# Transfers for later stages issued in the layer normalisations' blocks, and a six-buffer expert ring with a quarter of the shared expert moved behind it

## The chip, the cores and the metric

The kernel runs on one core of a Trainium2 chip. The metric is the device time in microseconds of one execution. Three runs of the kernel before are given, with their median; one further execution was taken with the hardware profiler, and all rows below are of that one. TensorE (PE) does the matrix products, VectorE (DVE) and ScalarE (ACT) the elementwise work, GpSimd (POOL) small vector work and the indirect transfers, SyncE (SP) issues most of the other transfers.

## The reference

Four layers, each a cross-attention and a feed-forward network on 1024 tokens of width 256, with a residual stream `x` and a scalar gate for each step:

```python
x = x + tanh(g_xattn[l]) * Ll_xattn_ref(_layernorm(x), ctx_2048, ...)
x = x + tanh(g_ffn[l])   * Ll_ffn_ref(_layernorm(x), ...)
```

The feed-forward networks that the change touches are these. Layer 1 has one network of 704 inner columns. Layer 2 has 16 experts, four of them for each token, and a shared expert of 352 inner columns. Layer 3 has 8 experts of 512 inner columns, one for each token, and a shared expert of 512:

```python
logits = x @ router_w.T
top_vals, top_idx = jax.lax.top_k(logits, 1)
scores = full(-inf).at[arange(T)[:, None], top_idx].set(top_vals); scores = sigmoid(scores)
xr = x[None] * scores.T[:, :, None]
gate, up = split(einsum('eth,ehf->etf', xr, gate_up_proj), 2)
routed = einsum('etf,efh->eth', up * silu(gate), down_proj).sum(axis=0)
shared = silu(x @ shared_gate_w) * (x @ shared_up_w) @ shared_down_w
return shared + routed
```

## The kernel before

The eight steps run one after the other. Tokens are eight tiles of 128. The work of each step is cut into blocks (`nc.Block()`): in a block each engine has its own instruction stream, synchronised by semaphores, and at the end of a block all engines meet before the next block begins. An attention and the feed-forward step ahead of it share a stage; at the end of a stage one more block clears the semaphores (L96).

**Layer normalisation** (`layernorm`, L203) is one block: statistics on DVE, the power on POOL, half of the rows normalised by ACT and half by DVE, transposes on PE. SP has nothing to do in it.

**Transfers for later stages** have blocks of their own. `Loads` (L1802) issues a list of weights half on SP (L1811) and half on ACT (L1816); its `finish` (L1819) is a block that only waits for them. `FfnWeights` (L266) issues the first two chunks of a feed-forward's weights on SP (L278, L279) in a block. So a stage begins with one to three blocks that only issue transfers, and then comes the layer normalisation. In `ffn2` (L1323) the weights of the following attention are issued by `meanwhile` (two blocks, L1807 and L1932) between the experts and the shared expert.

**The shared expert of layer 3** runs in `ffn` (L284), four chunks of 128 inner columns in a loop. Beside it POOL (`scatter`, L947 on) scatters the tokens, scaled by their score, to expert slots in DRAM, reads all slots back with one transfer (`xg`, L955), and fetches the weights of the first three slot tiles.

**The experts of layer 3** (`sparse_ffn`, L919) work on 15 slot tiles of 128 tokens, in slot order; which expert a tile belongs to is known only at run time (`widx`), so POOL fetches its weights (1.5 MiB) by an indirect transfer. One block transposes `xg` (L970). The next is a loop of five passes of three tiles (`unroll` 3, with three weight buffers): PE does the products P(m) of tile m (32 matmuls, L1018), then the output products O(m-1) of the tile before (8 matmuls, L1027); POOL fetches the weights of tile m when O(m-3) is done (L943); SP writes each output tile to DRAM (L1064) and at the end waits for the writes (`y_out`). A third block gathers the rows back to token order (POOL, L1078) and adds them to `acc` (DVE, L1089). `add_gated` (L391) adds `acc` times the gate to the residual (L398).

**The experts of layer 2** (`experts2`, L1213) are unrolled, 16 of them; SP waits for `y_out` at the end of their block. Then `shared_ffn` (L1123) runs four chunks of the shared expert beside the gather (POOL, L1353), and after each chunk DVE adds the gathered rows of two token tiles to `acc` (`combine`, L1364).

**The attention of layer 3** ends with a pipeline of 32 units on DVE (L2365 to L2298): `quantise(n)` rounds the output of unit n to fp8, PE projects it (`output`, L2129), and `add_out(n)` adds the projection to the residual. `add_out(i - 4)` stands ahead of `quantise(i - 3)` in every iteration.

Of the kernel before, what the change touches and what calls it, by code (L numbers as in the profile page):

```python
# [202 lines left out]
def layernorm(c, src, dst, dstT, eps=1e-5, clear=None):  # L203
# [3 lines left out]
    with ExitStack() as st:  # L207
# [4 lines left out]
        with nc.Block() as block:  # L212
            @block.vector
# [51 lines left out]
class FfnWeights:  # L265

    def __init__(self, c, st, gu, dn, f):
# [5 lines left out]
        with c.nc.Block() as block:  # L274
            @block.sync
            def _(sp):
                for b in range(2):
                    sp.dma_start(self.wgu[:, b], gu[b]).then_inc(self.gu_in[b], 16)  # L278
                    sp.dma_start(self.wd[:, b], dn[b]).then_inc(self.dn_in[b], 16)  # L279
# [630 lines left out]
def ffn1(c):  # L910
# [10 lines left out]
def sparse_ffn(c, name, chunks, f, choices, tiles, unroll, put, get, widx, weight, shared, acc, slots_zeroed):  # L921

    nc, d = c.nc, c.dram  # L930
    rows = tiles * P
    xs, ys = d[name + "_slots"], d[name + "_outs"]
    wgu, wdn = chunks * KC * 2 * f, chunks * HID
    with ExitStack() as st:
        scattered, x_in, y_out = (c.sem(st, n) for n in ("scattered", "x_in", "y_out"))
        with ExitStack() as inner:
            xg = c.sb(inner, "xg", [P, tiles, HID])
            xgT = c.sb(inner, "xgT", [P, KC, rows])
            w = c.sb(inner, "w", [P, unroll, wgu + wdn])
            w_in = [c.sem(st, f"w_in{u}") for u in range(unroll)]  # L940

            def fetch(m):
                nc.gpsimd.indirect_dma_start(  # L943
                    w[:, m % unroll, :], None, d[name + "_w"][:, :],
                    bass.IndirectOffsetOnAxis(ap=widx[:, m:m + 1], axis=0)).then_inc(w_in[m % unroll], 16)

            def scatter(pool):  # L947
                pool.wait_ge(slots_zeroed, 16)
                for t in range(NT):
                    for k in range(choices):  # L950
                        nc.gpsimd.indirect_dma_start(
                            xs[:, :], bass.IndirectOffsetOnAxis(ap=put[:, t, k:k + 1], axis=0), c.norm[:, t, :],
                            None).then_inc(scattered, 16)
                pool.wait_ge(scattered, 16 * NT * choices)
                pool.dma_start(xg[:], xs[0:rows].rearrange("(t p) d -> p t d", p=P)).then_inc(x_in, 16)  # L955
                for m in range(unroll):
                    fetch(m)
                pool.wait_ge(x_in, 16)

            ffn(c, shared, c.xT, acc, beside=scatter)  # L960
            turned, stored = c.sem(st, "turned"), c.sem(st, "stored")
            with nc.Block() as block:
                groups = [(g, min(g + 4, tiles)) for g in range(0, tiles, 4)]

                @block.tensor
                def _(pe):
                    for n, (lo, hi) in enumerate(groups):
                        for k in range(KC):
                            for t in range(lo, hi):
                                last = nc.tensor.transpose(c.psum[:, 2 * n + k, (t - lo) * P:(t - lo + 1) * P],  # L970
                                                           xg[:, t, k * P:(k + 1) * P], c.ident[:])
                            last.then_inc(turned, 1)

                @block.scalar
                def _(act):
                    for n, (lo, hi) in enumerate(groups):
                        act.wait_ge(turned, 2 * n + 1)
                        nc.scalar.activation(xgT[:, 0, lo * P:hi * P], c.psum[:, 2 * n, 0:(hi - lo) * P],
                                             ACT.Copy).then_inc(stored, 1)

                @block.vector
                def _(dve):
                    for n, (lo, hi) in enumerate(groups):
                        dve.wait_ge(turned, 2 * n + 2)
                        nc.vector.tensor_copy(xgT[:, 1, lo * P:hi * P], c.psum[:, 2 * n + 1, 0:(hi - lo) * P]
                                              ).then_inc(stored, 1)
            sg = c.sb(inner, "silu", [f, unroll, chunks, P])
            hT = c.sb(inner, "hT", [f, unroll, chunks, P])
            products, silu_done, h_done, outputs, y_stored = (c.sem(st, n) for n in (
                "products", "silu_done", "h_done", "outputs", "y_stored"))  # L990

            wide = 2 * chunks * P > 512

            def gates(u):
                return c.psum[0:f, u, 0:chunks * P]

            def ups(u):
                return c.psum[0:f, u + unroll, 0:chunks * P] if wide else c.psum[0:f, u, chunks * P:2 * chunks * P]

            with nc.Block() as block:
                @block.gpsimd
                def _(pool):
                    for m in range(unroll, tiles):
                        pool.wait_ge(outputs, m - unroll + 1)
                        fetch(m)

                @block.tensor
                def _(pe):
                    def products_of(i, u):  # L1010
                        m = unroll * i + u
                        pe.wait_ge(w_in[u], 16 * (i + 1))
                        wait(pe, y_stored, m - unroll + 1)
                        for side in range(2):
                            for n in range(chunks):
                                for k in range(KC):
                                    at = (n * KC + k) * 2 * f + side * f
                                    last = nc.tensor.matmul((ups if side else gates)(u)[:, n * P:(n + 1) * P],  # L1018
                                                            w[:, u, at:at + f], xgT[:, k, bass.ds(m * P, P)],
                                                            start=k == 0, stop=k == KC - 1)  # L1020
                        last.then_inc(products, 1)

                    def output(i, u):
                        m = unroll * i + u
                        pe.wait_ge(h_done, m + 1)
                        for n in range(chunks):
                            last = nc.tensor.matmul(c.psum[:, u, 0:HID], hT[:, u, n, :],  # L1027
                                                    w[0:f, u, wgu + n * HID:wgu + (n + 1) * HID], start=n == 0,
                                                    stop=n == chunks - 1)
                        last.then_inc(outputs, 1)  # L1030

                    run_tiles(pe, delayed("G", "D", unroll), {"G": products_of, "D": output}, count=tiles // unroll)

                @block.scalar
                def _(act):
                    def silu(i, u):
                        m = unroll * i + u
                        act.wait_ge(products, m + 1)
                        nc.scalar.activation(sg[:, u].rearrange("p n t -> p (n t)"), gates(u), ACT.Silu
                                             ).then_inc(silu_done, 1)  # L1040
# [899 lines left out]
def attn3(c, before):  # L1940
# [3 lines left out]
    with ExitStack() as st:  # L1944
# [18 lines left out]
        if not begun:  # L1963
            fetch()
# [1050 lines left out]
```

## Time and profile before

| | us |
|---|---|
| median of 3 runs | 1847.94 |
| lowest and highest run | 1841.0 and 1854.17 |
| profiled execution, its time | 1843.67 |
| profiled execution, its span | 1841.9 |
| PE, DVE, ACT, POOL busy in it | 1439.1, 1063.7, 716.5, 526.0 |
| mean granted TensorE clock | 0.849 of full |

The span runs from the first to the last instruction that the profiler saw. PE is busy in 78% of it, but the share is a mean over eight steps. The chain of work that ended last holds one instruction only, so where the time goes is read from the timeline of each place that the change touches.

### The profile page before, as it was taken

What the parts mean: (1) busy time and instruction counts of PE and PEld (TensorE: products, weight loads), DVE (VectorE), ACT (ScalarE), POOL (GpSimd) and SP (SyncE); (2) the same over time, 40 slices, a digit from 0 to 9 for tenths busy, and PEclk for the clock granted to TensorE, in tenths of its full rate; (3) what the DMA queues carried; (4) which work ended last, traced back from release to release, by engine and by line L of the source; (5) the groups of instructions that cost most, each with busy time, mean ns of one, the idle gap of its engine ahead of it and who ended that gap; (6) DMA issues with size and microseconds to landing.
All of it is one profiled execution on the core that took longest, in us unless ns stands there. A gap on an engine that the chain in (4) does not pass through costs nothing. (4 is left out here: it accounts for less than half of the span.)

```text
span 1841.9 us, 24566 instructions
## 1 busy us (share of the span) xinstructions
PE 1439.1 (78%) x8078; PEld 989.0 (54%) x8078; DVE 1063.7 (58%) x2546; ACT 716.5 (39%) x1398; POOL 526.0 (29%) x756
## 2 busy tenths in 40 slices
PE   4899983699998759747776378478889999948784
PEld 2666653355555535523333275245777778844773
DVE  3676754322223243588886633778899888843212
ACT  2454531111110311178886121266666767611100
POOL 1121110000000000101111134377788888712012
PEclk9899986799999869875555588779899999968997
DMA  5000000333321011039999354111100100014363
GB/s 195 1 0 0 0 0 22 83 100 80 99 81 40 1 52 34 1 71 183 183 187 156 143 184 127 40 47 35 58 24 24 32 16 1 1 60 185 118 253 128
DMA packets 182059, 140.29 MB, mean 76 GB/s; under 512 B 143084, under 2 KB 161356, under 8 KB 179660
## 3 DMA queue, kind: packets, MB, share of 16 engines
q1 hardware_dynamic: 173436, 101.08, 22.8%
q0 software_dynamic: 5728, 33.95, 5.3%
q10 hardware_dynamic: 2800, 4.06, 0.6%
q8 instruction: 51, 0.84, 0.2%
q14 instruction: 44, 0.36, 0.1%
HBM read 94.09 MB, written 9.31 MB: 56 GB/s over the span
## 5 line engine op out<-in xcount | busy, mean ns | idle before, releaser
L2275 POOL TENSOR_SCALAR qs<-qs,neg_mean,rstdh 128x128 f32<-128x128 f32 x384 | 215.9, 576 | 3.4
L853 PE MATMUL psum<-xT,wgu 128*128 128x512 f32 x384 | 175.0, 599 | 5.0 <-DMA wd<-in_L_dn 5.0
L237 POOL TENSOR_TENSOR rstd<-ve,mhalf 128x4 f32<-128x4 f32 x20 | 20.5, 1026 | 546.5 <-DVE ve L225 546.5
L2858 DVE TENSOR_REDUCE m<-psum 128x1 f32<-128x1024 f32 x128 | 151.4, 1219 | 28.8 <-PE psum L2782 27.0
L2828 ACT ACTIVATE pi<-psum,nb,sq 128x1024 uint16<-128x1024 f32 x128 | 153.0, 1200 | 21.6 <-POOL nb L2846 20.8
L886 DVE TENSOR_TENSOR hT<-psum,silu 128x512 f32<-128x512 f32 x48 | 33.2, 691 | 186.7 <-ACT silu L876 186.7
L177 PE MATMUL psum<-ident,norm 128*128 128x128 f32 x144 | 34.4, 425 | 108.6 <-ACT norm L252 88.4
L853 PEld LDWEIGHTS psum<-xT,wgu 128*128 128x128 f32 x384 | 73.8, 193 | 78.7 <-issue 70.9
L876 ACT ACTIVATE silu<-psum 128x512 f32<-128x512 f32 x48 | 28.7, 597 | 220.8 <-PE psum L853 220.8
L2782 PE MATMUL psum<-kT,qT 64*128 64x512 bf16 x256 | 76.9, 599 | 30.3 <-ACT pi L2828 27.5
L1779 POOL TENSOR_TENSOR rstdh<-veh,mhalf 128x4 f32<-128x4 f32 x40 | 40.3, 1007 | 182.1 <-DVE veh L1688 182.1
L2271 POOL TENSOR_TENSOR rstdh<-veh,mhalf 128x12 f32<-128x12 f32 x32 | 74.0, 2311 | 63.6 <-DVE veh L2336 63.6
L864 PE MATMUL psum<-wd,hT 128*128 128x256 f32 x384 | 90.8, 379 | 0.4 <-DVE hT L891 0.4
L2846 POOL TENSOR_SCALAR nb<-m,less 128x1 f32<-128x1 f32 x128 | 33.8, 264 | 199.5 <-DVE m L2858 199.5
L864 PEld LDWEIGHTS psum<-wd,hT 128*128 128x128 f32 x384 | 72.9, 190 | 30.7 <-issue 22.5
L177 PEld LDWEIGHTS psum<-ident,norm 128*128 128x128 f32 x144 | 25.1, 212 | 118.0 <-ACT norm L252 96.6
L2322 DVE BATCH_NORM_STATS2 st<-qs 128x6 f32<-128x128 f32 x384 | 80.1, 275 | 14.3 <-ACT qs L2161 14.3
L2792 PEld LDWEIGHTS psum<-v,pT 128*128 128x128 bf16 x1024 | 37.3, 106 | 84.2 <-DMA pT<-pi 60.6
L326 PE MATMUL psum<-xT,wgu 128*128 128x512 f32 x160 | 74.7, 622 | 8.1 <-DVEq L358 8.1
L2129 PE MATMUL psum<-wp,attnT 128*128 128x256 f32 x512 | 76.6, 306 | 4.2 <-DVE attnT L2298 4.2
L2078 PE MATMUL psum<-wq,xq 128*128 128x512 f32 x256 | 70.9, 420 | 10.3 <-DVE xq L2298 10.0
L2129 PEld LDWEIGHTS psum<-wp,attnT 128*128 128x128 f32 x512 | 69.6, 204 | 13.5 <-issue 11.6
(372 smaller groups left out, 3229.1 us busy)
## 6 DMA issues: line engine op xcount, KB each, us to landing
experts<-in_L_w SPq DMA_DIRECT2D x16, 608.0 KB, 6.3
wgu<-in_L_gu SPq DMA_DIRECT2D x30, 256.0 KB, 2.7
by_row<-L_comb SPq DMA_DIRECT2D x16, 384.0 KB, 4.4
by_row<-L_comb SPq DMA_DIRECT2D x16, 256.0 KB, 4.7
raw<-in_L_wproj SPq DMA_DIRECT2D x8, 512.0 KB, 3.6
L_outs<-xg SPq DMA_DIRECT2D x31, 128.0 KB, 1.8
wd<-in_L_dn SPq DMA_DIRECT2D x24, 128.0 KB, 2.5
L_wq<-in_L_wq SPq DMA_DIRECT2D x1, 2048.0 KB, 20.9
```

Source lines behind the costliest of these rows:

```text
L177: last = c.nc.tensor.transpose(c.psum[:, t // 2, k * 256 + t % 2 * P:k * 256 + t % 2 * P + P], src[:, t, k * P:(k + 1) * P], c.ident[:])
L326: last = nc.tensor.matmul(c.psum[0:f, 2 * half + u, :], wgu[:, b, k, u * f:(u + 1) * f], xT[:, k, half * HALF:(half + 1) * HALF], start=k ...
L853: last = nc.tensor.matmul(c.psum[:, 2 * half + side, :], wgu[:, u, k, side * P:(side + 1) * P], c.xT[:, k, half * HALF:(half + 1) * HALF], ...
L864: last = nc.tensor.matmul(c.psum[:, 4 + 2 * half + q // 2, q % 2 * HID:(q % 2 + 1) * HID], hT[:, half, q * P:(q + 1) * P], wd[:, u, :], st ...
L2078: last = nc.tensor.matmul(ps[:, bank, :], xq[:, XQ[s], k, tile], w_[:, low, k, :], start=k == 0 and low == 0, stop=k == KC - 1 and low == 1)
L2129: last = nc.tensor.matmul(ps[:, bank, 0:HID], attnT[:, h, :], weights.wp[:, x % 2, low, h, :], start=h == 0 and low == 0, stop=h == 7 and ...
L2271: chain.after(g.tensor_tensor(rstd[:, n % 2, :], ve[:, n % 2, :], mhalf[:], ALU.pow))
L2275: last = g.tensor_scalar(part, part, neg_mean[:, n % 2, col:col + 1], rstd[:, n % 2, col:col + 1], ALU.add, ALU.mult)
L2322: chain.add(g.bn_stats(st6[:, 4 * ((1, 2, 0)[j]) + h, :], qs[:, slot(n, (1, 2, 0)[j]), h * HD:(h + 1) * HD]))
L2782: last = nc.tensor.matmul(c.psum[:, 2 * ((i * H + h) % 3) + f, :], qT[rows, int(h % 2 != f), h // 2, i * P:(i + 1) * P], kT[rows, h, :], s ...
L2828: nc.scalar.activation(pi[:, h % RING2, :], c.psum[:, 2 * ((i * H + h) % 3):2 * ((i * H + h) % 3) + 2, :].rearrange("p b n -> p (b n)"), A ...
L2858: g.tensor_reduce(m[:, h:h + 1], c.psum[:, 2 * ((i * H + h) % 3):2 * ((i * H + h) % 3) + 2, :], XY, ALU.max).then_inc(max_ready, 1)
```

## The change

It does the following.

- `layernorm` takes a function `transfers`, which is SP's stream in its block. The blocks of `Loads`, `FfnWeights`, `finish` and the slot clearing are gone: their transfers, all on SP now, and their waits stand in SP's stream of a layer normalisation. In the first attention the transfers still have a block of their own (`begin`), and one transfer that had a second block is in the same list.
- In `ffn2` the last attention's weights are issued by SP in the block of `shared_ffn`, ahead of its own; POOL, ahead of its gather, waits for `y_out`, and not SP at the end of `experts2`. `combine` scales the weights by the gate once, adds to the residual, and adds the gated `acc` before the last two token tiles; `add_gated` is gone there.
- `ffn3` runs chunks 0 to 2 of the shared expert with `shared_ffn` beside the scatter, which now issues six fetches; then `experts3`, unrolled over 15 tiles, with the transposes in the same block, six weight buffers (the fetch of tile m follows O(m-6)), two signals per tile so that the silu starts after the gates' products; then chunk 3 of the shared expert beside the gather.
- In the last attention, for the iterations after the last new unit, `quantise(i - 3)` stands ahead of `add_out(i - 4)`, and its wait for the projection before stands at its last operation.

```diff
-def layernorm(c, src, dst, dstT, eps=1e-5, clear=None):
+def layernorm(c, src, dst, dstT, eps=1e-5, clear=None, transfers=None, zeros=None):
...
         with nc.Block() as block:
+            if transfers is not None:
+                block.sync(transfers)
...
             def _(pool):
+                if zeros is not None:
+                    nc.gpsimd.memset(zeros[0][:], 0.0).then_inc(zeros[1], 1)
...
-def ffn0(c):
+def ffn0(c, loads):
...
-        layernorm(c, c.resid, c.norm, c.xT)
+        layernorm(c, c.resid, c.norm, c.xT, transfers=loads.issue)
...
-        loads = Loads(c, [(down_s, c.dram["L1_ffn_down_s"].partition_broadcast(P))])
         early = FfnWeights(c, st, c.dram["L1_gu"], c.dram["L1_dn"], P)
-        layernorm(c, c.resid, c.norm, c.xT, clear=acc)
-        loads.finish()
+        def transfers(sp):
+            early.issue(sp)
+            sp.dma_start(down_s[:], c.dram["L1_ffn_down_s"].partition_broadcast(P)).then_inc(scale_in, 16)
+            loads.issue(sp)
+            sp.wait_ge(scale_in, 16)
+
+        layernorm(c, c.resid, c.norm, c.xT, clear=acc, transfers=transfers)
...
+class Experts3:
+    TILES, RING, F, CHUNKS = (TOK + 8 * (P - 1)) // P, 6, 128, 4
...
+def experts3(c, experts, xg, y_out):
...
+            def _(pool):
+                for m in range(experts.RING, T):
+                    pool.wait_ge(outputs, m - experts.RING + 1)
+                    experts.fetch(c, m)
...
+                def products_of(m):
+                    b = m % experts.RING
+                    pe.wait_ge(experts.w_in[b], 16 * (m // experts.RING + 1))
+                    if m < 4:
+                        pe.wait_ge(stored, 3 if m < 2 else 4)
+                        pe.wait_ge(copied, 3 if m < 2 else 4)
+                    wait(pe, y_stored, m - 3)
...
+                for m in range(T + 1):
+                    if m < T:
+                        products_of(m)
+                    if m >= 1:
+                        output(m - 1)
...
-                sp.wait_ge(y_out, 16 * E)
...
-        with nc.Block() as block:
-            @block.sync
-            def _(sp):
-                for m in range(2):
-                    experts.load(c, sp, m)
-        layernorm(c, c.resid, c.norm, c.xT, clear=acc)
+        def transfers(sp):
+            early.issue(sp)
+            for m in range(2):
+                experts.load(c, sp, m)
+
+        layernorm(c, c.resid, c.norm, c.xT, clear=acc, transfers=transfers)
...
-        experts2(c, experts, rows_out, token_of, y_out)
-        if meanwhile is not None:
-            meanwhile()
+        experts2(c, experts, rows_out, token_of, xg, y_out)
 
         def gather(pool):
+            pool.wait_ge(y_out, 16 * experts.COUNT)
...
+            if j == 3:
+                chain.after(nc.vector.scalar_tensor_tensor(out=c.resid[:], in0=acc[:], scalar=c.gate[:, 6:7],
+                                                           in1=c.resid[:], op0=ALU.mult, op1=ALU.add))
...
-        shared_ffn(c, early, c.xT, acc, 0, 4, beside=gather, combine=combine)
-        add_gated(c, acc, 6)
+        shared_ffn(c, early, c.xT, acc, 0, 4, beside=gather, combine=combine, transfers=fetch)
...
+        layernorm(c, c.resid, c.norm, c.xT, clear=acc, transfers=transfers, zeros=(zeros, cleared))
+        router3(c, put, experts.widx, tiles)
...
+            for m in range(experts.RING):
+                experts.fetch(c, m)
+            pool.wait_ge(x_in, 16)
+
+        shared_ffn(c, early, c.xT, acc, 0, 3, beside=scatter)
+        experts3(c, experts, xg, y_out)
...
+        shared_ffn(c, early, c.xT, acc, 3, 4, beside=gather, combine=combine)
...
-                    wait(dve, f_ready, n)
...
-                    round_fp8(attnT[:].rearrange("p h n -> p (h n)"), at, big, a_ready)
+                    round_fp8(attnT[:].rearrange("p h n -> p (h n)"), at, big, a_ready, (f_ready, n))
...
-                    if live(i - 4):
+                    if i <= NS and live(i - 4):
                         add_out(i - 4)
                     if live(i - 3):
                         quantise(i - 3)
                         quantised += 1
+                    if i > NS and live(i - 4):
+                        add_out(i - 4)
```

## Rows read from the trace of the kernel before

**Rows 1.** The page's first line.
```profile
span 1841.9 us, 24566 instructions
```
**Rows 2.** Timeline, expert loop: start us, us, engine line op [idle before <-releaser]
```profile
1715.22 7.38 PE L1018 MATMUL psum<-xgT,w 128*128 128x128 f32 x64 [0.92 <-PEq L962]
...
1722.44 1.89 PE L1027 MATMUL psum<-w,hT 128*128 128x256 f32 x8
...
1724.17 1.05 PE L1018 MATMUL psum<-xgT,w 128*128 128x128 f32 x8
...
1762.86 1.38 PE L1018 MATMUL psum<-xgT,w 128*128 x10 [2.22 <-DMA w<-in_L_w,widx]
```
**Rows 3.** Busy time in a stretch (last: PEclk, DMA share, GB/s); fetches' landing, first issue.
```profile
1681.00:1694.00 13.00, 13.00 (x40) 7.22 (x39) 4.65 (x7) 3.07 (x4) 0.99 (x2) 1.00 1.02 395
...
DMA to landing us min/median/max: 7.1/7.7/19.0
...
1678.79 1.02 POOL L943 DMA_INDIRECT w<-in_L_w,widx  x1 [0.30 <-issue]
```
**Rows 4.** Timeline, layer 3's shared expert, fourth chunk, and the transposes.
```profile
1698.70 7.03 PE L326 MATMUL psum<-xT,wgu 128*128 128x512 f32 x16
...
1709.22 1.29 DVE L379 TENSOR_TENSOR acc<-psum,acc 128x512 f32<-128x512 f32 x2 [0.44 <-PE psum L336]
...
1710.84 1.39 PE L970 MATMUL psum<-ident,xg 128*128 128x128 f32 x11 [1.65 <-PEq L299]
```
**Rows 5.** Timeline, from the last expert tile to the end.
```profile
1817.13 0.42 DVE L1055 COPY xg<-psum 128x256 f32<-128x256 f32 x1 [1.20 <-PE psum L1027]
...
1820.52 0.95 POOL L1078 DMA_INDIRECT back<-L_outs,put  x1 [17.59 <-PEq L1073]
...
1823.29 0.42 DVE L1089 TENSOR_TENSOR acc<-back,acc 128x256 f32<-128x256 f32 x1 [5.74 <-DMA back<-L_outs,put]
...
1833.08 2.35 DVE L398 SCALAR_TENSOR_TENSOR resid<-acc,gate,resid 128x2048 f32<-128x2048 f32 x1 [0.53 <-PEq L1073]
```
**Rows 6.** Timeline, from layer 3's attention to its layer normalisation.
```profile
1631.33 0.31 POOL L1105 MEMSET zeros<- 128x256 f32 x1 [26.16 <-POOLq L96]
...
1638.20 1.40 DVE L219 BATCH_NORM_STATS2 stats<-resid 128x6 f32<-128x256 f32 x4 [8.32 <-PEq L274]
```
**Rows 7.** Timeline, the last unit of layer 3's attention.
```profile
1617.79 2.17 ACT L2188 ACTIVATE norm<-psum,smooth_inv 128x128 bf16<-128x128 f32 x8 [2.18 <-PE psum L2116]
...
1622.23 0.42 DVE L2359 TENSOR_SCALAR norm<-norm 128x1024 bf16<-128x1024 bf16 x1
...
1624.33 1.22 DVE L2298 TENSOR_TENSOR attnT<-norm 128x1024 fp32r<-128x1024 bf16 x1
```
**Rows 8.** Timeline, first transfers and first statistics of layers 0, 1 and 2.
```profile
283.72 0.43 DVE L219 BATCH_NORM_STATS2 stats<-resid 128x6 f32<-128x256 f32 x1 [3.72 <-PEq L1807]
...
666.64 0.36 SPq L1811 DMA_DIRECT2D L_wq<-in_L_wq  x1
...
673.06 1.08 DVE L219 BATCH_NORM_STATS2 stats<-resid 128x6 f32<-128x256 f32 x3 [7.40 <-PEq L274]
...
683.77 6.65 PE L326 MATMUL psum<-xT,wgu 128*128 128x512 f32 x11 [1.72 <-DVEq L358]
...
1014.17 0.36 SPq L278 DMA_DIRECT2D wgu<-in_L2s_gu  x1
...
1017.57 1.41 DVE L219 BATCH_NORM_STATS2 stats<-resid 128x6 f32<-128x256 f32 x4 [4.78 <-PEq L1333]
```
**Rows 9.** Timeline, layer 2's shared expert, gather and gated add.
```profile
1125.63 2.83 PE L1154 MATMUL psum<-xT,wgu 128*88 128x512 f32 x3 [8.63 <-PEq L1932]
1126.22 0.94 POOL L1353 DMA_INDIRECT back<-L_outs,get  x1 [40.59 <-POOLq L1932]
...
1165.52 0.95 POOL L1353 DMA_INDIRECT back<-L_outs,get  x1 [0.30 <-issue]
...
1175.78 2.35 DVE L398 SCALAR_TENSOR_TENSOR resid<-acc,gate,resid 128x2048 f32<-128x2048 f32 x1 [0.54 <-PEq L1133]
```
**Rows 10.** Waits of SP's queue: us in total, times, longest us.
```profile
SPq L1819 <- PEq L1819: 2.0, 6, 0.6
```

More of the change, by code:

```diff
@@ L273, in __init__, with issue @@
         self.wd = c.sb(st, "wd", [f, 2, dn.shape[2]])
-        with c.nc.Block() as block:
-            @block.sync
-            def _(sp):
-                for b in range(2):
-                    sp.dma_start(self.wgu[:, b], gu[b]).then_inc(self.gu_in[b], 16)
-                    sp.dma_start(self.wd[:, b], dn[b]).then_inc(self.dn_in[b], 16)
+    def issue(self, sp):
+        for b in range(2):
+            sp.dma_start(self.wgu[:, b], self.gu[b]).then_inc(self.gu_in[b], 16)
+            sp.dma_start(self.wd[:, b], self.dn[b]).then_inc(self.dn_in[b], 16)
 def ffn(c, early, xT, acc, scaled=False, beside=None):
@@ L1097, in clear_slots, with __init__, fetch @@
-def clear_slots(c, st, name, tiles):
-    nc = c.nc
-    zeros = c.sb(st, "zeros", [P, HID])
-    cleared, slots_zeroed = c.sem(st, "cleared"), c.sem(st, "slots_zeroed")
-    with nc.Block() as block:
-        @block.gpsimd
-        def _(pool):
-            nc.gpsimd.memset(zeros[:], 0.0).then_inc(cleared, 1)
-        @block.sync
-        def _(sp):
-            sp.wait_ge(cleared, 1)
-            sp.dma_start(c.dram[name + "_slots"][0:tiles * P].rearrange("(t p) d -> p t d", p=P),
-                         zeros[:].unsqueeze(1).to_broadcast([P, tiles, HID])).then_inc(slots_zeroed, 16)
-    return slots_zeroed
+class Experts3:
+    TILES, RING, F, CHUNKS = (TOK + 8 * (P - 1)) // P, 6, 128, 4
+    GU, DN = CHUNKS * KC * 2 * F, CHUNKS * HID
+    def __init__(self, c, st):
+        self.w = c.sb(st, "experts", [P, self.RING, self.GU + self.DN])
+        self.w_in = [c.sem(st, f"expert_in{b}") for b in range(self.RING)]
+        self.widx = c.sb(st, "widx", [P, self.TILES], U32)
+    def fetch(self, c, m):
+        b = m % self.RING
+        c.nc.gpsimd.indirect_dma_start(self.w[:, b, :], None, c.dram["L3_w"][:, :],
+                                       bass.IndirectOffsetOnAxis(ap=self.widx[:, m:m + 1], axis=0)
+                                       ).then_inc(self.w_in[b], 16)
@@ L1120, in delayed, with shared_ffn @@
     return steps
-def shared_ffn(c, early, xT, acc, first, last, beside=None, combine=None):
+def shared_ffn(c, early, xT, acc, first, last, beside=None, combine=None, transfers=None):
     nc, gu, dn, f, wgu, wd, gu_in, dn_in = c.nc, early.gu, early.dn, early.f, early.wgu, early.wd, early.gu_in, early.dn_in
@@ L1138, in _ @@
             def _(sp):
+                if transfers is not None:
+                    transfers(sp)
                 for n, j in enumerate(chunks):
@@ L1805, in __init__, with issue, wait, begin @@
         self.c, self.waits = c, waits
-        self.sp_in, self.act_in = c.sem(None, "sp_in"), c.sem(None, "act_in")
-        with c.nc.Block() as block:
-            @block.sync
-            def _(sp):
-                for buf, src in waits[0::2]:
-                    sp.dma_start(buf[:], src).then_inc(self.sp_in, 16)
-            @block.scalar
-            def _(act):
-                for buf, src in waits[1::2]:
-                    act.dma_start(buf[:], src).then_inc(self.act_in, 16)
-    def finish(self):
+        self.landed = c.sem(None, "landed")
+    def issue(self, sp):
+        for buf, src in self.waits:
+            sp.dma_start(buf[:], src).then_inc(self.landed, 16)
+    def wait(self, sp):
+        sp.wait_ge(self.landed, 16 * len(self.waits))
+    def begin(self):
+        self.act_landed = self.c.sem(None, "act_landed")
         with self.c.nc.Block() as block:
@@ L1853, in attn0 @@
         w.append((mask[64:128], c.dram["mask"]))
+        w.append((c.router, c.dram["L0_router"]))
         loads = Loads(c, w)
[L1855 removed]
+        loads.begin()
         if before is not None:
             before(c)
[L1858 to L1859 removed]
+        layernorm(c, c.resid, c.norm, c.xT, transfers=loads.wait_both)
         qT = c.sb(st, "qT", [P, 2, NH, SEQ])
@@ L1929, in load_kv, with begin @@
             sp.dma_start(self.kv[:, n], c.dram["L3_wkvx"][:, :, at:at + 512]).then_inc(self.kv_in, 16)
-    def begin(self, c):
-        with c.nc.Block() as block:
-            @block.sync
-            def _(sp):
-                for n in range(2):
-                    self.load(c, sp, n)
-                self.load_kv(c, sp, 0)
+    def begin(self, c, sp):
+        for n in range(2):
+            self.load(c, sp, n)
+        self.load_kv(c, sp, 0)
 def attn3(c, before):
@@ L1954, in attn3, with fetch @@
         weights = Attn3Weights(c, st)
-        begun = []
-        def fetch():
-            begun.append(Loads(c, w))
-            weights.begin(c)
-        if before is not None:
-            before(c, fetch)
-        if not begun:
-            fetch()
+        loads = Loads(c, w)
+        def fetch(sp):
+            loads.issue(sp)
+            weights.begin(c, sp)
+        before(c, fetch)
         weights.allocate(c, st)
         layernorm(c, c.resid, c.norm, None)
-        layernorm(c, c.norm, c.norm, c.xT)
-        begun[0].finish()
+        layernorm(c, c.norm, c.norm, c.xT, transfers=loads.wait)
         units, pieces, number = weights.UNITS, weights.pieces, weights.number
@@ L2297, in round_fp8 @@
                     chain.after(g.tensor_tensor(at, at, magnitude, ALU.add))
+                    if read is not None:
+                        wait(dve, *read)
                     g.tensor_tensor(out, at, magnitude, ALU.subtract).then_inc(ready, 1)
@@ L2424, in attn1 @@
         loads = Loads(c, w)
-        if before is not None:
-            before(c)
-        layernorm(c, c.resid, c.norm, c.xT)
-        loads.finish()
+        before(c, loads)
+        layernorm(c, c.resid, c.norm, c.xT, transfers=loads.wait)
         qT = c.sb(st, "qT", [P, 2, TOK])
@@ L2608, in attn2 @@
         loads = Loads(c, w)
-        if before is not None:
-            before(c)
-        layernorm(c, c.resid, c.norm, c.xT)
-        loads.finish()
+        before(c, loads)
+        layernorm(c, c.resid, c.norm, c.xT, transfers=loads.wait)
         qT = c.sb(st, "qT", [P, 2, H // 2, TOK], BF16)
```

289 lines of the change are left out of this document (123 added, 166 removed).

## Prediction

> **What bounds the kernel now.** First the page: the profiled span is 1841.9 us [rows 1], the execution's own time 1843.67, so 1.8 us lie around the span. The busy shares don't say what this change is worth, since it touches eight short places; so I read the timeline of each place, and asked which engine's start waits for what there.
>
> In layer 3's expert loop a pair P(m), O(m) costs 5.34 us of PE: two P lie between 1715.22 and 1722.44, so P = 3.61, and O(0) between 1722.44 and 1724.17, so O = 1.73 [rows 2]. The fetch of tile m starts after O(m-3); with the delayed output only one pair lies between it and P(m), and a fetch lands after 7.7 us [rows 3]. So each tile lacks about 7.7 - 5.34 = 2.4 us, and the row of one wait says 2.22 for the weights [rows 2]. The loop is bound by a latency: with several fetches and the slot read in flight the queue moved 395 GB/s while PE was busy for 13.00 of 13.00 us at granted clock 1.00, the 2.4 GHz level [rows 3]. Ahead of the layer normalisations the rows show DVE idle until blocks of issues are over [rows 6, 8]; between layer 2's experts and its shared expert PE is idle for 8.63 us [rows 9].
>
> **The change part by part** (gains in us).
>
> *Experts of layer 3.* With six buffers four pairs, 21.4 us, lie between O(m-6) and P(m), against 7.7 for the landing: 13.7 to spare. Supply: 1.573 MB per 5.34 us is 295 GB/s, below the 395 measured. The first six fetches follow each other on POOL from 1678.79 on [rows 3]; at 395 GB/s a fetch takes 4.0 us, so six and the slot read (1.97 MB, 5.0 us) are in near 1708, and P(3) starts only some 16 us after P(0), near 1720. So no wait is left: 15 x 5.34 + 0.42 for the last copy = 80.5 instead of 102.3 (1715.22 to 1817.13 + 0.42 [rows 2, 5]): 21.8. Transposes to P(0) took 1715.22 - 1710.84 = 4.38 [rows 4], of which 0.92 is the block boundary [rows 2]; it goes, the copies stay: 0.6 (bounds 0 and 0.92). Sum **22.4**. If PE must still wait for products' readers, 19; the early silu signal makes that unlikely.
>
> *The moved quarter.* The first block loses its fourth chunk. Alone that chunk lasts from 1698.70 to 1709.22 + 1.29, 11.81 [rows 4]; it begins while the third chunk's adds still run (1.29 and a wait of some 0.2), so 10.3 go. The slot read was issued ahead of the first fetch at 1678.79 and drains in the 395 GB/s stretch [rows 3], so the block doesn't wait for it instead (bound: some 2 us). At the end the chunk comes back: from the last copy 0.33 (SP's last issue) + 0.5 (boundary, as the 0.53 ahead of the last operation [rows 5]) + 11.81 + 2.35 (the gated `acc`, one big operation) + 8 adds at 0.42 and about 0.1 of chaining, 4.1, + what followed the last operation, 1841.9 - (1833.08 + 2.35) = 6.47 [rows 1, 5]: 25.6. Before it was 1841.9 - 1817.55 = 24.35: 1.2 lost. The gather hides under it: its start is at most 1820.52 - 1817.55 = 2.97 after the copy, seven more at 1.27 [rows 9], landing 2.77 [rows 5], so 14.6 against 15.0 when the adds begin. Net **9.1**; bounds 6 and 11.
>
> *Layer 3's start.* POOL's memset stood at 1631.33, the statistics at 1638.20 [rows 6]; now both start with the block: **6.9**. The zeros are written under the normalisation and router, long before the scatter.
>
> *End of the last attention.* The last quantisation stands behind an addition that waits for PE. Its input is there when ACT ends, 1617.79 + 2.17 = 1619.96, and it began at 1622.23 [rows 7]: **2.3**. Its four operations ahead of the projection wait take 2.10 to 1624.33 [rows 7], so the only operation that still needs the projection comes at 1622.06 or later, about when that is done; at worst 0.2 late.
>
> *Starts of layers 0, 1, 2.* Before the statistics lay 673.06 - 666.64 = 6.42 (layer 1), 1017.57 - 1014.17 = 3.40 (layer 2), and 3.72 idle in layer 0, of which one boundary of some 1.2 stays [rows 8]: 6.42 + 3.40 + 2.5 = **12.3**. What they did moves to SP, in blocks in which SP was free. Layer 1 has most: 14 transfers. At 0.36 each [rows 8] and some 0.1 between, 6.5 us, in a normalisation that lasts 10.7 (673.06 to 683.77 [rows 8]): covered. Nothing is queued behind them on SP but the block's end; the weights of the first chunk are the first to be issued.
>
> *Layer 2's shared expert.* PE was done at 1125.63 - 8.63 = 1117.0 and can start after one boundary, some 1.3: 7.3. The first three matmuls took 2.83 / 3 = 0.94 each [rows 9], against 7.03 / 16 = 0.44 in a warm chunk [rows 4]. That is the lower level, 1.2 GHz, after an idle stretch; a short gap should leave five of them quick: 2.5, or nothing. The moved `add_gated` saves 0.54 of boundary, but its 2.35 comes back ahead of the last adds, plus a scaling of the weights. The gather can become the end: 32 issues at (1165.52 - 1126.22) / 31 = 1.268 [rows 9], from about 1120 (the outputs' landing, on POOL now), last start 1159.3, landed 2.77 later at 1162.1; the big operation ends near 1163.7. So PE decides, narrowly. **9.5**, bounds 3 and 12.
>
> The Trainium skill speaks against this overlap: by "SBUF — State Buffer", section "Who interferes with whom", a VectorE instruction with two SBUF inputs and a GpSimd instruction that reads SBUF exclude each other for their whole length. *By rows:* in the kernel before, the gather ran beside such adds too, and its last issue stood 0.30 behind the one ahead of it, for "issue" and not for DVE [rows 9]. By the rule taken at its fullest, 24 adds of 0.42, 10 us, would delay the gather and the sum would be 6.4 smaller, 58.3; I keep the row.
>
> *Finish blocks.* Five go. SP's queue sat 2.0 / 6 = 0.33 us in each such boundary [rows 10]; with entering it about 0.45: **2.2**.
>
> Sum: 22.4 + 9.1 + 6.9 + 2.3 + 12.3 + 9.5 + 2.2 = **64.7**. 1843.67 - 64.7 = 1779.0 for a profiled execution; the median of the runs lies 4.3 above the profiled one, so 1783.
>
> **The rivals.**
>
> *Fetches stay slow.* If six queued fetches gave no more than one at a time, 1.573 MB in 7.7 us is 204 GB/s. Fifteen fetches from 1678.79 [rows 3] would end near 1678.8 + 15 x 7.7 = 1794; P(14) would start there instead of 14 x 5.34 = 75 us after P(0) (1715.22 - 10.3 - 0.6 = 1704.3), near 1779: 15 late, 12 to 24 as the slot read and the writes share in it, 1795 to 1807. Against it: 395 GB/s [rows 3]; but that stretch held the slot read, which is no indirect transfer.
>
> *SP's issues stretch.* In layer 3's start five issues and their boundaries took 6.87 [rows 6], up to 1.37 each. At that price layer 1's 14 take 19.2 against 10.7 of cover: 8.5 later, and 1791. Against it: the 0.36 of the single issues [rows 8].
>
> *GpSimd excluded by VectorE* (the mechanism above): gathers 6.4 late, 1789. Against it: the 0.30 [rows 9].
>
> *Slower than before.* The unrolled expert stage issues 600 small matmuls with no long pause. If TensorE were granted the 1.2 GHz level there, a pair would cost twice 5.34 and the stage 80 us more, +15 net: 1858. It decides from about 64.7 / 80 = 80% of the stage at the lower level. Against it: clock 1.00 with PE fully busy [rows 3].
>
> **How the numbers follow.** Forecast 0.75, slow fetches 0.12, stretched issues 0.08, exclusion 0.03, lower clock 0.02. Predicted: 1783. Its own range: the terms at their poor ends (19, 6, 5.9, 1, 9, 3, 1.7) give 46, at their good ends 72; not all fall one way, so 52 to 72 and the scatter of the runs: 1768 to 1797. All but a third of the slow fetches, 0.04, and the clock, 0.02, lie below 1803; a tenth of the forecast is left to the sides, so the range is 1767 to 1803. About 1% is what a measurement of this kernel can tell from no change; 1% below is 1829, and all cases but the lower clock lie below it: faster 0.96, same 0.02, slower 0.02 (the clock, in part or whole, and an unforeseen wait).
>
> **What would show it.** Right: P starts every 5.3 us in layer 3 and no wait for `in_L_w`; statistics directly after each stage's boundary; PE in layer 2's shared expert about 1.3 after the experts, its first matmuls near 0.44; the last quantisation 2.3 earlier against ACT's end; in the last block, adds that wait for the chunk and not for `back`. Wrong: waits of PE for the weights from tile 6 on; SP's issues outlasting ACT's last store in a layer normalisation; a gather pitch well above 1.27; granted clock under 1.00 in the expert stage.

## The result, and the profile after

| | before | after |
|---|---|---|
| median of four runs each, us | 1847.12 | 1797.15 |
| lowest and highest run, us | 1841.0 and 1854.17 | 1793.08 and 1806.42 |
| profiled span, us | 1841.9 | 1793.5 |
| mean granted TensorE clock | 0.849 | 0.858 |

The ratio of the runs is 0.9756, with a 95% interval of 0.9726 to 0.9786. The kernel is faster by 50 us; 64.7 were forecast. The span fell by 48.4.

The timeline of layer 3's feed-forward in the changed kernel (start us, us, engine line op out<-in xcount [idle before <-releaser]):

```profile
1633.85 9.13 PE L1091 MATMUL psum<-xT,wgu 128*128 128x512 f32 x16 [6.05 <-PEq L716]
...
1654.09 0.94 POOL L944 DMA_INDIRECT experts<-in_L_w,widx  x1 [0.30 <-issue]
...
1667.11 1.29 DVE L1125 TENSOR_TENSOR acc<-psum,acc 128x512 f32<-128x512 f32 x2 [0.44 <-PE psum L1100]
1681.80 5.37 PE L973 MATMUL psum<-ident,xg 128*128 128x128 f32 x30 [14.73 <-PEq L1068]
...
1687.39 7.38 PE L988 MATMUL psum<-xgT,experts 128*128 128x128 f32 x64 [0.22 <-ACT xgT L1012]
...
1767.16 0.42 DVE L1035 COPY xg<-psum 128x256 f32<-128x256 f32 x1 [1.30 <-PE psum L998]
1768.38 7.11 PE L1091 MATMUL psum<-xT,wgu 128*128 128x512 f32 x16 [1.25 <-PEq L961]
...
1780.30 2.35 DVE L1361 SCALAR_TENSOR_TENSOR resid<-acc,gate,resid 128x2048 f32<-128x2048 f32 x1
1782.69 4.13 DVE L1365 SCALAR_TENSOR_TENSOR resid<-back,gate,resid 128x256 f32<-128x256 f32 x8
```

The experts run as forecast: from P(0) at 1687.39 to the end of the last copy, 1767.58, are 80.2 us instead of 102.3 [rows 2, 5], and the waits of PE in that stretch hold no wait for weights. But ahead of them PE stands still for 14.73 us.
```profile
L1068 POOLq DRAIN  x1: 23664/23664/23664, 1657.8 to 1657.8; - x1
...
DMA to landing us min/median/max: 7.3/9.8/26.8
```

POOL reaches the end of its stream at 1657.8, when the slots are in, and its DRAIN lasts 23.66 us, to 1681.5. The sixth fetch was issued at 1654.09; with the longest landing of the list, 26.8, it is in at 1680.9. So the engine's DRAIN at the end of the block seems to wait until its indirect transfers have landed. The kernel before has the same row. Its block is L299 (POOL's and DVE's rows), and its shared expert begins at:

```profile
L299 POOLq DRAIN  x1: 12421/12421/12421, 1688.4 to 1688.4; - x1
...
L299 DVEq DRAIN  x1: 1142/1142/1142, 1709.4 to 1709.4; - x1
...
1665.15 5.33 PE L326 MATMUL psum<-xT,wgu 128*128 128x512 f32 x6 [6.41 <-DVEq L358]
```

There it ended at 1700.8, under the fourth chunk, which ran to 1710.5 [rows 4]. The change took that cover away and doubled what had to land.

Busy time in stretches of the changed kernel (us, PE, PEld, DVE, ACT, POOL busy, PEclk, DMA share, GB/s):

```profile
1665.00:1672.00 7.00, 2.07 (x10) 1.49 (x8) 2.58 (x4) 0.00 (x0) 0.00 (x0) 1.00 1.03 430
1672.00:1680.00 8.00, 0.00 (x0) 0.00 (x0) 0.00 (x0) 0.00 (x0) 0.00 (x0) 0.50 0.77 327
1680.00:1690.00 10.00, 7.98 (x53) 7.80 (x54) 2.60 (x4) 2.84 (x5) 0.00 (x0) 0.71 0.01 2
...
1700.00:1720.00 20.00, 20.00 (x152) 19.18 (x151) 4.46 (x8) 2.27 (x4) 3.74 (x4) 1.00 0.94 332
```

In the gap only the transfer queue works. It also costs the clock: 0.50 is granted in the gap, the 1.2 GHz level, and still from 1682 to 1685, when the transposes run; thirty of them take 5.37 us.

The other places, same columns as the first timeline: the first statistics of layers 0, 1, 2 and 3, the last attention's end, and layer 2's shared expert.

```profile
282.67 1.40 DVE L222 BATCH_NORM_STATS2 stats<-resid 128x6 f32<-128x256 f32 x4 [0.88 <-PEq L96]
...
665.07 1.41 DVE L222 BATCH_NORM_STATS2 stats<-resid 128x6 f32<-128x256 f32 x4 [1.02 <-PEq L96]
...
1006.87 1.41 DVE L222 BATCH_NORM_STATS2 stats<-resid 128x6 f32<-128x256 f32 x4 [1.41 <-PEq L96]
...
1607.24 1.41 DVE L222 BATCH_NORM_STATS2 stats<-resid 128x6 f32<-128x256 f32 x4 [1.49 <-PEq L96]
...
1595.79 2.17 ACT L2168 ACTIVATE norm<-psum,smooth_inv 128x128 bf16<-128x128 f32 x8 [2.18 <-PE psum L2096]
1597.99 0.43 DVE L2340 TENSOR_SCALAR norm<-norm 128x1024 bf16<-128x1024 bf16 x1 [2.09 <-ACT norm L2168]
...
1108.65 8.77 PE L1091 MATMUL psum<-xT,wgu 128*88 128x512 f32 x16 [1.25 <-PEq L1161]
...
1109.88 0.94 POOL L1288 DMA_INDIRECT back<-L_outs,get  x1 [34.96 <-DMA L_outs<-xg]
...
1125.82 2.06 DVE L1306 SCALAR_TENSOR_TENSOR resid<-back,weight,resid 128x256 f32<-128x256 f32 x4 [1.21 <-DMA back<-L_outs,get]
...
1128.71 3.69 PE L1100 MATMUL psum<-wd,hT 88*128 88x256 f32 x16 [0.96 <-issue]
...
1134.91 1.19 POOL L1288 DMA_INDIRECT back<-L_outs,get  x1 [0.30 <-issue]
...
1149.36 0.94 POOL L1288 DMA_INDIRECT back<-L_outs,get  x1 [0.30 <-issue]
...
1156.80 4.13 DVE L1306 SCALAR_TENSOR_TENSOR resid<-back,weight,resid 128x256 f32<-128x256 f32 x8
```

In layers 0, 1 and 2 DVE's idle time before the statistics is 0.88, 1.02 and 1.41 instead of 3.72, 7.40 and 4.78 [rows 8]; in layer 3 it is 1.49 instead of 8.32 [rows 6]. The last quantisation starts 0.03 after ACT's end instead of 2.27 after it [rows 7].

### The profile page after: what moved, and what is told of

Read it like the earlier page. It is cut to its first block and busy times, and to the rows that moved or that the text cites. A ratio compares the mean times of both kernels' runs of the same rounds, so it can differ in the third digit from the quotient of the medians.

```text
span 1793.5 us, 24149 instructions
## 1 busy us (share of the span) xinstructions
PE 1435.8 (80%) x8078; PEld 990.7 (55%) x8078; DVE 1065.3 (59%) x2547; ACT 715.7 (40%) x1397; POOL 528.3 (29%) x756
## 5 line engine op out<-in xcount | busy, mean ns | idle before, releaser
L857 PE MATMUL psum<-xT,wgu 128*128 128x512 f32 x384 | 175.6, 601 | 4.8 <-DMA wd<-in_L_dn 4.8
L2807 ACT ACTIVATE pi<-psum,nb,sq 128x1024 uint16<-128x1024 f32 x128 | 153.0, 1199 | 22.1 <-POOL nb L2825 21.1
L2141 ACT ACTIVATE qs<-psum 128x512 f32<-128x512 f32 x96 | 56.7, 600 | 41.7 <-PE psum L2058 26.8
```

The costliest lines, as they stand in the source:

```text
L857: last = nc.tensor.matmul(c.psum[:, 2 * half + side, :], wgu[:, u, k, side * P:(side + 1) * P], c.xT[:, k, half * HALF:(half + 1) * HALF], ...
L2141: nc.scalar.activation(dst, ps[:, place["P", n, j] % 2, :], ACT.Copy).then_inc(evacuated, 1)
L2807: nc.scalar.activation(pi[:, h % RING2, :], c.psum[:, 2 * ((i * H + h) % 3):2 * ((i * H + h) % 3) + 2, :].rearrange("p b n -> p (b n)"), A ...
```

## The experiments

Theory A: at a block's end POOL waits for the landing of the indirect transfers that it issued in the block, and in the changed kernel that is the time lost. Theory B: POOL itself is busy for some 3.7 us with each indirect transfer, behind its row. Theory C: PE lacks weights or slots, since six fetches share the DMA engines. The measure is the time from the first matmul of layer 3's shared expert to P(0): 50.07 before (1715.22 - 1665.15), 53.54 in the changed kernel (1687.39 - 1633.85), and about 39.2 by the prediction's step.

**Two, or four, of the six fetches beside the shared expert**, the others at the start of the experts' block (4 in the place of both 2s for the second run):

```diff
-            for m in range(experts.RING):
+            for m in range(2):
                 experts.fetch(c, m)
...
-                for m in range(experts.RING, T):
-                    pool.wait_ge(outputs, m - experts.RING + 1)
+                for m in range(2, T):
+                    if m >= experts.RING:
+                        pool.wait_ge(outputs, m - experts.RING + 1)
                     experts.fetch(c, m)
```

> The changed kernel, but POOL issues two of the first six weight fetches beside the shared expert, and the other four at the start of the experts' block. Theory A (the end of a block on POOL waits until the indirect transfers issued in it have landed; in the changed kernel POOL's DRAIN lasts 23.7 us and ends with the sixth landing at 1680.9): two fetches and the slot read are in near 1665, ahead of the chunk's end at 1668.4, so the transposes start near 1669.7 at the high clock and P(0) near 1673.6 instead of 1687.4; about 14 us less, 1783. Theory B (POOL's own work for an indirect transfer goes on behind its row, some 4 us for each issue): the first block shrinks alike, but the four issues in the next block delay the later fetches, 1783 to 1790. Theory C (PE lacks the first weights or slots, because six fetches share the engines): the wait moves to the later tiles, 1793 or more.

> As the run with two, but with four fetches beside the shared expert. Theory A: the fourth landing is two fetches of 4.0 us ahead of the sixth, so POOL's DRAIN ends near 1673 and P(0) starts near 1679: 8 us less than the changed kernel, 1789. Theory B: also some 8. Theory C: no less than 1793.

With two the median was 1782.22, ratio to the kernel before 0.9678 (0.9662 to 0.9694); with four 1789.38, 0.9717 (0.9701 to 0.9733). POOL's DRAIN (L1069 in both), the transposes and P(0), with two:

```profile
L1069 POOLq DRAIN  x1: 8282/8282/8282, 1658.3 to 1658.3; - x1
...
1635.49 9.22 PE L1092 MATMUL psum<-xT,wgu 128*128 128x512 f32 x16 [6.08 <-PEq L716]
...
1670.45 3.47 PE L974 MATMUL psum<-ident,xg 128*128 128x128 f32 x30 [1.65 <-PEq L1069]
...
1674.14 7.38 PE L989 MATMUL psum<-xgT,experts 128*128 128x128 f32 x64 [0.22 <-ACT xgT L1013]
```

and with four:

```profile
L1069 POOLq DRAIN  x1: 16182/16182/16182, 1654.0 to 1654.0; - x1
...
1670.42 6.43 PE L974 MATMUL psum<-ident,xg 128*128 128x128 f32 x30 [6.23 <-PEq L1069]
1676.69 7.35 PE L989 MATMUL psum<-xgT,experts 128*128 128x128 f32 x64
```

With two the DRAIN ends at 1666.6, before the chunk; PE's idle time is the 1.65 of a plain boundary, the transposes take 3.47, and 38.65 us lie ahead of P(0), close to the prediction's 39.2. With four it is 46.22 (from 1630.47). The DRAIN grows by (23.66 - 8.28) / 4 = 3.85 us a fetch; 1.573 MB in 3.85 us is 409 GB/s. Theory C falls: the fetches that were moved came later, and no tile waited for its weights.

**Small transfers.** A and B agree on this so far, since each issue brings 1.5 MB. So two fetches and four small transfers, of 128 KB each:

```diff
+            for m in range(2, 6):
+                nc.gpsimd.indirect_dma_start(small[:, m, :], None, d["L3_slots"][:, :],
+                                             bass.IndirectOffsetOnAxis(ap=put[:, m:m + 1], axis=0)
+                                             ).then_inc(small_in, 16)
             pool.wait_ge(x_in, 16)
```

> As the run with two fetches, and POOL issues four more indirect transfers beside the shared expert that nothing uses, of 128 KB each instead of 1.5 MB. Theory A (the DRAIN waits for landings): 0.5 MB more at about 400 GB/s is 1.3 us, so from the shared expert's first matmul to P(0) it takes 38.7 to 40.5 us, as with two fetches (38.65). Theory B (each indirect transfer holds POOL for some 3.7 us behind its row, whatever its size): six issues take 53.5 us, as in the changed kernel.

POOL's DRAIN, the shared expert's start and P(0):

```profile
L1069 POOLq DRAIN  x1: 10270/10270/10270, 1660.8 to 1660.8; - x1
...
1637.14 9.91 PE L1092 MATMUL psum<-xT,wgu 128*128 128x512 f32 x16 [6.06 <-PEq L716]
...
1676.48 7.38 PE L989 MATMUL psum<-xgT,experts 128*128 128x128 f32 x64 [0.22 <-ACT xgT L1013]
```

39.34 us, as with two fetches; the one time was 1784.34. Six issues with 3.7 MB drain in 10.27 us where six with 9.4 MB took 23.66. The DRAIN goes by the bytes that land, and not by a fixed piece of POOL's work for each issue: B falls. In all ten profiles, that of the kernel before among them, it ends 0.5 to 0.7 us after the last landing of the indirect transfers issued in the shared expert's block. Whether POOL only waits until then, or still has work in step with the bytes, no run separates.

**The fourth chunk back beside the scatter**, with six fetches and with two; the gather and the gated additions are then a block of their own at the end:

```diff
-        shared_ffn(c, early, c.xT, acc, 0, 3, beside=scatter)
+        shared_ffn(c, early, c.xT, acc, 0, 4, beside=scatter)
...
-        shared_ffn(c, early, c.xT, acc, 3, 4, beside=gather, combine=combine)
+        with nc.Block() as block:
+            block.gpsimd(gather)
+            @block.vector
+            def _(dve):
+                combine(dve, 0)
```

> The changed kernel with the fourth chunk back beside the scatter, six fetches there; the gather and the gated adds in a block of their own at the end. Theory A: the chunk only fills the time of POOL's DRAIN, so P(0) stays within 1 us of the changed kernel's, and the end, without the chunk, takes 2.97 + 7 x 1.27 + 2.77 + 0.5 + 6.5 = 21.6 from the last copy instead of 25.9: 4 us less, 1793. The prediction's step (the moved quarter is worth 9.1 net, no wait in its place): 9 us more, 1806.

> The fourth chunk back beside the scatter and two fetches there. Theory A: the chunk's end near 1678.7 decides, P(0) near 1684, 3.5 less than the changed kernel, and the end 4.3 less: 1789. Against the run with two fetches and the moved quarter (1783) this gives what moving the quarter is worth without the DRAIN: 6 us (prediction: 9.1).

With six 1791.74 (0.9724, 0.9708 to 0.9741), with two 1789.2 (0.9725, 0.9707 to 0.9743). With six fetches there the chunk indeed only fills the DRAIN: 53.84 us to P(0) with it (1691.58 - 1637.74), 53.54 without. With two it counts, 49.36 (1681.99 - 1632.63) against 38.65. The end is shorter without it, from the last copy 21.7 us (1793.5 - 1771.77) against 25.9. So by these rows moving the quarter lost 4 us in the changed kernel, and is worth 10.7 - 4.2 = 6.5 once the DRAIN is out of the way. The medians say 7.0 for the gain. For the loss they say 5.4, but the two profiled spans are equal (1793.5), since the run with the chunk back reached layer 3's shared expert 3.9 us later. Four timeline rows at the end of the run with six show something else:

```profile
1772.57 2.35 DVE L1361 SCALAR_TENSOR_TENSOR resid<-acc,gate,resid 128x2048 f32<-128x2048 f32 x1 [0.79 <-PEq L961]
1773.74 2.00 POOL L1355 DMA_INDIRECT back<-L_outs,put  x1 [29.44 <-DMA L_outs<-xg]
1776.05 0.95 POOL L1355 DMA_INDIRECT back<-L_outs,put  x1 [0.30 <-issue]
1777.31 0.95 POOL L1355 DMA_INDIRECT back<-L_outs,put  x1 [0.31 <-issue]
```

The first gather starts beside a DVE operation with two SBUF inputs. It takes 2.00 instead of 0.95 us and ends 0.8 after that operation.

**Three buffers instead of six** (`RING` 6 to 3, nothing else):

> The changed kernel with three weight buffers instead of six, unrolled loop and all else as it is. Theory (the buffers remove the waits): first matmul of the shared expert to P(0) 42.5, from the line of 38.65 for two and 46.22 for four fetches, so 11 less than the changed kernel; but PE waits about 2.4 per tile again for the weights, P(0) to the last copy 100 to 104 instead of 80.2; together 1808. Rival (the unrolled order and the early silu signal remove them): 80 to 84 for the experts, 1786.

1802.87 (0.9776, 0.9731 to 0.982). PE's waits from P(0) to the end (line waited for: us in total, times, longest us), and the first of them in the timeline:

```profile
PE psum L988 <- DMA experts<-in_L_w,widx: 15.3, 11, 2.6
...
1690.57 3.84 PE L988 MATMUL psum<-xgT,experts 128*128 128x128 f32 x32 [2.41 <-DMA experts<-in_L_w,widx]
```

The experts take 98.7 us (1673.75 to 1772.41). In this stage six buffers are worth 98.7 - 80.2 = 18.5; 102.3 - 98.7 = 3.6 is left for the rest of the rewritten stage, which no run takes apart. Of the 18.5 the changed kernel kept 6.6, since its three more early fetches cost 53.54 - 41.67 = 11.9 ahead of P(0). The waits were smaller than the 2.4 that I expected for each tile, 1.4 on the mean, hence 5 us under the expected time. P(0) came 41.67 after the first matmul, on the line of two and four fetches (42.5 expected).

**The transfers in a block of their own ahead of the normalisations**, all on SP, and layer 3's memset there with them:

```diff
+        if transfers is not None:
+            with nc.Block() as block:
+                block.sync(transfers)
...
         with nc.Block() as block:
-            if transfers is not None:
-                block.sync(transfers)
```

> The changed kernel with the transfers, and layer 3's memset, in a block of their own ahead of the layer normalisation, all on SP. The prediction's steps: 6.4 + 3.4 + 2.5 at the starts of layers 1, 2 and 0 and 6.9 at layer 3's come back, and four blocks that only wait, at 0.45: 21 us more, 1818. Rival (the issues lengthen the normalisations, so little was won): within 8 us of the changed kernel, 1805 or less.

1823.08 (0.9878, 0.9834 to 0.9922), 26 us above the changed kernel by the medians; by the profiled spans it is 29.9. The first statistics of the first attention and of layer 1:

```profile
28.70 1.41 DVE L227 BATCH_NORM_STATS2 stats<-resid 128x6 f32<-128x256 f32 x4 [13.87 <-PEq L213]
...
684.29 1.41 DVE L227 BATCH_NORM_STATS2 stats<-resid 128x6 f32<-128x256 f32 x4 [10.01 <-PEq L213]
```

About 5 of the 26 are none of the prediction's steps: in the first attention the wait for all weights now stands ahead of the normalisation, not beside it as in both kernels (statistics at 28.70 instead of 23.33). Some 21 are left by the medians, which is what was expected, but it is shared out otherwise. The idle time ahead of the statistics grew by 3.1 (layer 0), 9.0 (layer 1, with its 14 issues on one queue), 2.9 (layer 2) and 2.6 us (layer 3, which has one extra block here and had more before), together 17.6. Where the rest lies is not shown.

**A version that goes on from two fetches.** Each chunk of the shared expert in layers 2 and 3 is added, times the gate, straight to the residual, so the operation over all of `acc` is gone; in the last block three gathered tiles are added between the chunk's halves. In the diff `psum_pair` stands for the two token tiles' sums in PSUM:

```diff
-                            last_ = nc.vector.tensor_tensor(acc[:, t:t + 2, :], psum_pair, acc[:, t:t + 2, :], ALU.add)
+                            last_ = nc.vector.scalar_tensor_tensor(out=c.resid[:, t:t + 2, :], in0=psum_pair,
+                                scalar=gate, in1=c.resid[:, t:t + 2, :], op0=ALU.mult, op1=ALU.add)
```

> The run with two fetches, and in layers 2 and 3 each chunk of the shared expert is added, times the gate, straight to the residual, so that the big operation of 2.35 us on the path is gone twice; in the last block three of the eight gathered tiles are added between the two halves of the chunk. 2.35 less in layer 2 and about 4.5 less at the end than the run with two fetches (1782): 1775. If the longer VectorE operations beside GpSimd's gathers hold these up, 1779 to 1783.

1773.53 (0.9608, 0.9563 to 0.9653), the fastest of all. From the last copy, which ends at 1750.38, to the end of the span are 21.6 us instead of 25.9 with two fetches; in layer 2, from the shared expert's first matmul to the next statistics, are 50.4 instead of 52.3. The expected hold-up of the gathers, which would have given 1779 to 1783, did not come.

## Why the prediction came out as it did

The time lay in the range and on the forecast side, but the likeliest time was 14 us too low. That it lay in the range is partly luck: a stop ahead of P(0) was not among the rivals, and the range reached up to 1803 for other reasons, the poor ends of all terms and the slow fetches. By its own steps:

| step | forecast | measured, from the rows |
|---|---|---|
| experts, P(0) to last copy | 21.8 | 102.33 - 80.19 = 22.1 |
| first block to P(0) (10.3 + 0.6) | 10.9 | 50.07 - 53.54 = -3.5 |
| the end after the last copy | -1.2 | 24.35 - 25.92 = -1.6 |
| layer 3's start | 6.9 | 8.32 - 1.49 = 6.8 |
| end of the last attention | 2.3 | 2.27 - 0.03 = 2.2 |
| starts of layers 0, 1, 2 | 12.3 | 2.84 + 6.38 + 3.37 = 12.6 |
| layer 2's shared expert | 9.5 | 61.13 - 53.53 = 7.6 |
| finish blocks | 2.2 | not measured alone |
| sum | 64.7 | 46.2, without the finish blocks |

The row of layer 2's shared expert counts from PE's end in the experts' block (1117.0, and 1108.65 - 1.25 = 1107.40) to the end of DVE's last operation on the residual (1175.78 + 2.35 [rows 9], and 1156.80 + 4.13). The span fell by 48.4, some 2 more than the sum, but that these are the finish blocks is not shown. From the first statistics of the last attention to those of layer 3 the time fell by 14.0, from 459.8 (1638.20 - 1178.44) to 445.8 (1607.24 - 1161.48). The table accounts for 9.0 of it; the other 5 stand against some 3 by which the other stretches together grew beside the table's steps.

**The step that failed** is the sentence "so the block doesn't wait for it instead (bound: some 2 us)". It asked whether the block waits for the slot read and forgot that the block has other transfers under way. What it assumed of the slots and of the chunk held: the slots were in 11.5 us after their issue, and the chunk took its 10.3 (10.7 between the two runs with two fetches). But POOL's end of block comes with the landing of every indirect transfer that it issued there, and the change added three. Against the run with two fetches the loss is 53.54 - 38.65 = 14.9: 13.1 of stop (14.73 instead of 1.65) and 1.9 of slower transposes (5.37 instead of 3.47). Of the 16.3 us by which the span fell short of the forecast this step is 14.4 by the table. The bound of 2 us was too small because it was taken from one wait and not from all that the block's end gathers. The row that says it, L299's DRAIN of 12.42 us, lay in the trace of before; it was hidden, so no engine showed idle time for it, and I read the idle times only.

**A term of the wrong size.** Layer 2's shared expert gave 7.6 instead of 9.5. The gap fell from 8.63 to 1.25, as forecast. The first chunk's sixteen matmuls still took 8.77 (7.03 in a later chunk), against 9.69 before, so the clock gave back 0.9 and not 2.5: from 1108.6 to 1112.0 the mean granted clock was 0.54, although PE had stood still for 1.25 us only. The second chunk's output products came late (0.96 idle at 1128.71), since DVE, which makes their input, had waited for gathered rows (1.21 at 1125.82); the forecast had checked the gather against its end and not against each chunk.

**Right for the stated reason:** the six buffers (no wait for weights; the run with three has 15.3 us of them), the starts of the layers (the run with separate blocks), the last attention's order, the hidden gather at the end.

**The rivals.** Slow fetches would have given 1795 to 1807, and 1797 lies there, but not for that reason: the fetches came at 409 GB/s and no tile waited. Stretched issues did not come: layer 1's 14 issues went from 665.02 to 672.99, 8.0 us, and the normalisation's block ended near 674.8. That is closer than by the 6.5 us of the forecast, since the issues took 0.43 each and some more (two of them 1.89 together), but covered. The lower clock in the expert stage did not come either; the mean was 1.00 from P(0) to the last copy. (Its price of 1858 was added to a profiled execution; to the forecast of 1783 it would have come to 1863.) Of the exclusion of GpSimd by DVE the rows show little. The forecast argued against it with an idle time of 0.30, and that was the wrong column: the gather's own row can get longer, 1.19 instead of 0.94 beside the additions, and 2.00 beside the operation of 2.35. The pitch over 32 gathers is (1149.36 - 1109.88) / 31 = 1.274 against 1.268 before. The Trainium skill, "SBUF — State Buffer", section "Who interferes with whom", says that the two exclude each other for a whole instruction; these rows agree in part. The first gather beside the operation of 2.35 lost 1.05, about the 1.18 of it that were left, but of the twelve gathers of layer 2 that met additions of 0.52 seven kept their 0.95 and five lost at most 0.25, and no run tests the cause. The price was not the sum over all additions.

What stays open: why the last attention was 5 us shorter beside its end and layer 3's start (two of the runs, with the same code there, differ by 6.9: 448.2 with two fetches, 441.3 with the chunk back as well), and what the finish blocks are worth alone.

## What to carry to other kernels

Before a block is made shorter, list everything that its end gathers on each engine's queue, the hidden rows too: here a DRAIN of 12.4 us under a chunk of work was the next bound, and the same change doubled it. Indirect transfers that are needed only later belong behind the boundary, or few enough ahead of it to land under the work that is there: two fetches early and four late gave some 14 us for a change of a few lines. Work moved off a place is worth what bounds the place after the move; the quarter was worth 6.5 us where the block was bound by it and -4 where a transfer was.

## What the runs showed of the hardware

- POOL's DRAIN at the end of a block lasted until the indirect transfers that POOL had issued there were in: 8.28, 12.48, 16.18 and 23.66 us with two, three, four and six fetches of 1.573 MB, and 10.27 with two of them and four of 128 KB. SP's did not wait so for its direct transfers. In layer 2's normalisation of the changed kernel SP's last two issues, 608 KB each with a median landing of 6.3 us over all of them, and its DRAIN are these rows; the DRAIN lasts 0.12 us, and the two landed 5.0 and 6.2 us after their issue, at 1013.6 and 1015.1:

```profile
1008.54 0.88 SPq L1147 DMA_DIRECT2D experts<-in_L_w  x2
...
L212 SPq DRAIN  x1: 121/121/121, 1009.5 to 1009.5; - x1
...
experts<-in_L_w SPq DMA_DIRECT2D x16, 608.0 KB, 6.3
```

- Each indirect fetch of 1.573 MB that was added to two lengthened the DRAIN by 3.85 us, which is 409 GB/s.
- After 14.73 us without matmuls PE was granted the 1.2 GHz level (0.50), and thirty transposes took 5.37 us; after 1.65 us, at 1.00, they took 3.47. With 6.23 us of idle time they took 6.43, the first 3.6 us of it at 0.50; why longer than after 14.73 us is not shown.
